# Turning the query and key stacks of an attention stage by transposing DMAs instead of TensorE

**Trace summary.** The page is one execution under the profiler, slowest core; times in us unless marked ns, Lnnn a source line. Parts: engine busy times, 40 slices in busy tenths (PEclk is TensorE's granted clock), DMA queues, the critical chain, the costliest instruction groups (busy, mean ns, idle before and its releaser), DMA issues. The chain is left out here.

```text
span 1565.8 us, 39102 instructions
## 1 busy us (share of the span) xinstructions
PE 1280.0 (82%) x13563; PEld 904.7 (58%) x13563; DVE 1134.0 (72%) x2916; ACT 901.9 (58%) x1858; POOL 750.9 (48%) x1002
## 2 busy tenths in 40 slices
PE   6999999967888888642999867877888898998697
PEld 3777777753444444341666535655666666766565
DVE  4888888854666666471445756999989999999644
ACT  5777777724556566320222235777777787887442
POOL 0344433342444444468724625666666656565312
PEclk9999999986999999755999988999999999999889
DMA  6344444233000000001423310000000000000011
GB/s 189 62 89 87 87 87 87 54 61 135 8 7 10 7 7 0 2 19 50 112 59 84 81 33 13 10 18 9 15 11 12 5 9 5 5 0 2 15 48 34
DMA packets 122258, 63.73 MB, mean 41 GB/s; under 512 B 92947, under 2 KB 114196, under 8 KB 122134
## 3 DMA queue, kind: packets, MB, share of 16 engines
q1 hardware_dynamic: 114102, 40.16, 11.2%
q0 software_dynamic: 6464, 16.79, 3.8%
q10 hardware_dynamic: 1568, 5.11, 0.8%
HBM read 18.38 MB, written 16.52 MB: 22 GB/s over the span
## 5 line engine op out<-in xcount | busy, mean ns | idle before, releaser
L217 POOL TENSOR_TENSOR a_onhl<-a_on,a_onhl 128x384 f16<-128x384 f32 (+1 forms) x96 | 90.2, 944 | 210.8 <-ACT a_onhl L392 210.7
L1787 POOL TENSOR_TENSOR c_ogl<-c_og,c_ogh 128x256 f16<-128x256 f32 x128 | 90.9, 710 | 182.7 <-ACT c_ogh L2032 182.7
L915 ACT ACTIVATE b_probs<-b_ps_st 128x384 f32<-128x384 f32 x256 | 112.2, 493 | 57.7 <-PE b_ps_st L800 54.2
L1797 POOL TENSOR_SCALAR_AFFINE_SELECT c_sc<-c_sc 128x1024 f16<-128x1024 f16 x128 | 145.3, 1135 | 0.0
L2094 DVE SCALAR_TENSOR_TENSOR c_sc<-c_ps_sc,c_sc 128x384 f16<-128x384 f32 x256 | 129.9, 548 | 18.7 <-ACT c_sc L2017 18.4
L2017 ACT ACTIVATE c_sc<-c_ps_sc 128x384 f16<-128x384 f32 x256 | 112.9, 500 | 52.7 <-PE c_ps_sc L1899 52.3
L1479 ACT ACTIVATE m_hh<-m_ps_h 128x512 f16<-128x512 f32 x78 | 46.6, 597 | 166.8 <-PE m_ps_h L1390 164.2
L1897 PE MATMUL c_ps_sc<-c_qT,c_kT 64*128 64x256 f32 x512 | 92.5, 432 | 42.8 <-DVE c_sc L2094 42.1
L1607 DVE SCALAR_TENSOR_TENSOR m_hl<-m_ps_h,m_hh 128x512 f16<-128x512 f32 x78 | 53.9, 691 | 101.2 <-ACT m_hh L1479 99.7
L975 DVE TENSOR_REDUCE b_negmax<-b_ps_sc 128x4 f16<-128x512 f32 (+1 forms) x128 | 116.8, 958 | 11.1 <-PE b_ps_sc L779 11.1
L1914 PE MATMUL c_ps_att<-c_vh,c_sc 128*128 128x65 f16 x1536 | 94.0, 196 | 32.3 <-POOL c_sc L1797 30.3
(11 more groups left out here) (329 smaller groups left out, 4598.2 us busy)
## 6 DMA issues: line engine op xcount, KB each, us to landing
moe_rows<-b_zeros ACTq DMA_DIRECT2D x2, 2496.0 KB, 11.9
moe_out<-fin_tiles SPq DMA_DIRECT2D x78, 64.0 KB
a_piece<-in_L_ffn_W_dram POOLq DMA_DIRECT2D x8, 512.0 KB, 5.8
a_x_in<-in_L_attn_x_dram SPq DMA_DIRECT2D x16, 128.0 KB, 5.5
out_dram<-d_final POOLq DMA_DIRECT2D x8, 256.0 KB, 2.7
b_x_in<-x_all SPq DMA_DIRECT2D x14, 128.0 KB, 2.0
c_x_in<-x_all SPq DMA_DIRECT2D x14, 128.0 KB, 2.0
a_piece<-in_L_attn_w_qkv_dram POOLq DMA_DIRECT2D x3, 512.0 KB, 5.7
```

What stands on the lines that cost most here:

```text
L217: nc.gpsimd.tensor_tensor(onhl[:, p, t, 1, m0 * P:m1 * P], on[:, n % 2, 0:(m1 - m0) * P], onhl[:, p, t, 0, m0 * P:m1 * P], ALU.subtract).t ...
L915: nc.scalar.activation(probs[:, g % 2, hh, :], ps_st[hh % 2][:, 0:SC], ACT.Exp, scale=EXP_SCALE)\
L1787: nc.gpsimd.tensor_tensor(ogl[:, p, :, at], og[:, m % 2, :, :], ogh[:, p, :, at], ALU.subtract)\
L1797: nc.gpsimd.affine_select(out=diag, in_=diag, compare_op=ALU.is_ge, fill=0.0, base=0, pattern=[[0, 4], [0, 2], [1, P]], channel_multiplier ...
```

**Timings so far.**

| what | value |
|---|---|
| median of 3 runs | 1558.73 us (1558.1 to 1566.39) |
| profiled execution, own time | 1567.48 us |
| its span | 1565.8 us |
| mean granted TensorE clock | 0.923 |
| TensorE matmul busy, whole span | 1280.0 us (82%) |
| VectorE busy | 1134.0 us (72%) |
| ScalarE busy | 901.9 us (58%) |
| GpSimd busy | 750.9 us (48%) |
| stretch 500 to 560 us: TensorE, VectorE, ScalarE, GpSimd busy | 51.96, 41.26, 35.00, 27.63 of 60 us |

**Reference program.**

```python
def _L0_ffn_ref(x, Wq, Wk, Wv, gate_W, W1, b1, W2, b2, ln1_g, ln1_b, ln2_g, ln2_b):
    ...
    q = jnp.einsum('btd,hdf->bhtf', x, Wq)
    k = jnp.einsum('btd,hdf->bhtf', x, Wk)
    v = jnp.einsum('btd,hdf->bhtf', x, Wv)
    wei = jnp.einsum('bhtf,bhsf->bhts', q, k) * d ** (-0.5)
    mask = jnp.tril(jnp.ones((t, t), bool))
    wei = jnp.where(mask, wei, -jnp.inf)
    wei = jax.nn.softmax(wei, axis=-1)
    attn = jnp.einsum('bhts,bhsf->bhtf', wei, v)
    attn = attn.transpose(0, 2, 1, 3).reshape(b, t, d)
    y = x + layernorm(attn, ln1_g, ln1_b)
    ...
```

**Change tried.** The turns of both stacks leave TensorE, with the copies out of PSUM on ScalarE and VectorE. In their place SyncE issues two transposing DMAs per batch, from SBUF to SBUF, once the low parts of both stacks are there. `qs` and `ks` become two buffers each, and the memsets of their fixed columns twice as large; a turned stack is ordered by row tile, then group. The writes into a stack wait for the transposes of two batches before. At the start, the x turn and the first projection of batch 1 come ahead of the first scores.

```diff
-    qs = c.sb("b_qs", [P, TT, G * HH, CH], F16)
-    ks = c.sb("b_ks", [P, TT, G * HH, CH], F16)
-    qsT = c.sb("b_qsT", [P, 2, G, N], F16)
-    ksT = c.sb("b_ksT", [P, 2, G, N], F16)
+    qs = c.sb("b_qs", [P, 2, TT, G * HH, CH], F16)
+    ks = c.sb("b_ks", [P, 2, TT, G * HH, CH], F16)
+    qsT = c.sb("b_qsT", [P, 2, TT, G, P], F16)
+    ksT = c.sb("b_ksT", [P, 2, TT, G, P], F16)
...
+            def turn_stacks(b, p):
+
+                sp.wait_ge(lo_ready, 2 * b + 2)
+                if b > 1:
+                    sp.wait_ge(st_ready, (b - 1) * G * HH)
+                for src, dst, ready in ((qs, qsT, qsT_ready), (ks, ksT, ksT_ready)):
+                    sp.dma_start_transpose(dst[:, p, :, :, :].rearrange("p t g q -> p (t g) q"),
+                                           src[:, p, :, :, :].rearrange("p t h c -> p (t h c)")).then_inc(ready, 16)
+
             load(2, 0)
             load(3, 1)
-            with sp.Fori(1, B // 2 - 1) as i:
-                for p in range(2):
-                    b = 2 * i + p
+            sp.wait_ge(slots_set, 14)
+            turn_stacks(0, 0)
+            for b in range(B - 1):
+                if 2 <= b < B - 2:
                     sp.wait_ge(x_turned, b + 1)
-                    load(b + 2, p)
+                    load(b + 2, b % 2)
+                turn_stacks(b + 1, (b + 1) % 2)
...
-            nc.gpsimd.memset(qs[:, :, :, MROW:CH], 0.0).then_inc(slots_set, 1)
-            nc.gpsimd.memset(ks[:, :, :, MROW + 1:CH], 0.0).then_inc(slots_set, 1)
-            nc.gpsimd.memset(ks[:, :, :, MROW:MROW + 1], 1.0).then_inc(slots_set, 1)
+            nc.gpsimd.memset(qs[:, :, :, :, MROW:CH], 0.0).then_inc(slots_set, 1)
+            nc.gpsimd.memset(ks[:, :, :, :, MROW + 1:CH], 0.0).then_inc(slots_set, 1)
+            nc.gpsimd.memset(ks[:, :, :, :, MROW:MROW + 1], 1.0).then_inc(slots_set, 1)
...
-            def turn_stack(b, slot, stack):
-
-                if stack is qs:
-                    pe.wait_ge(lo_ready, 2 * b + 2)
-                else:
-                    pe.wait_ge(qsT_ready, b + 1)
-                for g in range(G):
-                    for t in range(TT):
-                        last = nc.tensor.transpose(side_h[:, g * N + t * P:g * N + (t + 1) * P],
-                                                   stack[:, t, g * HH:(g + 1) * HH, :].rearrange("p h c -> p (h c)"),
-                                                   identh[:, :])
-                last.then_inc(stacks_turned, 1)
-
...
                 if g == 0:
-                    pe.wait_ge(qsT_ready, b + 1)
-                    pe.wait_ge(ksT_ready, b + 1)
+                    pe.wait_ge(qsT_ready, 16 * (b + 1))
+                    pe.wait_ge(ksT_ready, 16 * (b + 1))
...
-                    if g == 1 and next1:
-                        turn_stack(b + 1, 1 - p, qs)
                     if g == 2 and not first:
                         if next1:
-                            pe.wait_ge(ksT_ready, b + 2)
+                            pe.wait_ge(lo_ready, 2 * b + 4)
                         turn_back(b - 1, 0)
...
-                    if g == 1 and next1:
-                        turn_stack(b + 1, 1 - p, ks)
...
             pe.wait_ge(slots_set, 14)
-            turn_stack(0, 0, qs)
-            turn_stack(0, 0, ks)
-            scores(0, 0, 0)
+            pe.wait_ge(lo_ready, 2)
             turn_x(1, 1)
             qkv(1, 0)
+            scores(0, 0, 0)
...
                 act.wait_ge(qkv_made, 2 * b + t + 1)
+                if t == 0 and not (isinstance(b, int) and b < 2):
+                    act.wait_ge(qsT_ready, 16 * (b - 1))
+                    act.wait_ge(ksT_ready, 16 * (b - 1))
...
-            def q_rows(b, p):
-                act.wait_ge(stacks_turned, 2 * b + 1)
-                nc.scalar.copy(qsT[:, p, :, :].rearrange("p g n -> p (g n)"), side_h).then_inc(qsT_ready, 1)
...
-                    if g == 1 and next1:
-                        q_rows(b + 1, 1 - p)
...
-            def k_rows(b, p):
-                dve.wait_ge(stacks_turned, 2 * b + 2)
-                nc.vector.tensor_copy(ksT[:, p, :, :].rearrange("p g n -> p (g n)"), side_h).then_inc(ksT_ready, 1)
...
-                    if g == 1 and next1:
-                        k_rows(b + 1, 1 - p)
...
-            k_rows(0, 0)
             dve.wait_ge(slots_set, 14)
+            x_lo(1)
+            qkv_lo(1, 1, 0)
             row_max(0, 0)
-            x_lo(1)
-            qkv_lo(1, 0)
```

More of the change, by code:

```diff
@@ L585, in stage_b_attention @@
     ps_side = c.ps("b_ps_side", [P, BANK])
-    side_h = ps_side[:, :].bitcast(F16)
     ps_mx = ps_st[0][:, SC:BANK].bitcast(F16)
@@ L598, in stage_b_attention @@
     lo_ready = c.sem("b_lo_ready")
-    stacks_turned = c.sem("b_stacks_turned")
     qsT_ready = c.sem("b_qsT_ready")
@@ L778, in scores @@
                         r0 = CH * hh
-                        last = nc.tensor.matmul(ps_sc[:, hh, c0:c1], qsT[r0:r0 + CH, p, g, t * P:(t + 1) * P],
-                                                ksT[r0:r0 + CH, p, g, 0:c1 - c0], start=False, stop=True,
+                        last = nc.tensor.matmul(ps_sc[:, hh, c0:c1].rearrange("p (s q) -> p s q", q=P), qsT[r0:r0 + CH, p, t, g, :],
+                                                ksT[r0:r0 + CH, p, 0:t + 1, g, :], start=False, stop=True,
                                                 skip_group_check=True)
@@ L798, in scores_t @@
                     nc.tensor.matmul(bank[:, 0:SC].rearrange("p (j t) -> p j t", t=P)[:, 0:3:2, :],
-                                     ksT[r0:r0 + CH, p, g, 0:P], qmT[r0:r0 + CH, g % 2, :], start=True, stop=True)
-                    nc.tensor.matmul(bank[:, P:N], ksT[r0:r0 + CH, p, g, P:N], qmT[r0:r0 + CH, g % 2, P:N],
+                                     ksT[r0:r0 + CH, p, 0, g, :], qmT[r0:r0 + CH, g % 2, :], start=True, stop=True)
+                    nc.tensor.matmul(bank[:, P:N], ksT[r0:r0 + CH, p, 1, g, :], qmT[r0:r0 + CH, g % 2, P:N],
                                      start=True, stop=True).then_inc(st_ready, 1)
@@ L894, in qkv_hi @@
                 act.wait_ge(qkv_made, 2 * b + t + 1)
+                if t == 0 and not (isinstance(b, int) and b < 2):
+                    act.wait_ge(qsT_ready, 16 * (b - 1))
+                    act.wait_ge(ksT_ready, 16 * (b - 1))
                 src = ps_side[:, 0:SC].rearrange("p (j h f) -> p j h f", j=3, f=F)
                 pair = [P, G * HH, 2, F]
-                nc.scalar.mul(qs[:, t, :, 0:2 * F].rearrange("p h (j f) -> p h j f", f=F),
+                nc.scalar.mul(qs[:, p, t, :, 0:2 * F].rearrange("p h (j f) -> p h j f", f=F),
                               src[:, 0, :, :].unsqueeze(2).broadcast_to(pair), 1.0 / 512)
-                nc.scalar.mul(ks[:, t, :, 0:CH].rearrange("p h (j f) -> p h j f", f=F)[:, :, 0:3:2, :],
+                nc.scalar.mul(ks[:, p, t, :, 0:CH].rearrange("p h (j f) -> p h j f", f=F)[:, :, 0:3:2, :],
                               src[:, 1, :, :].unsqueeze(2).broadcast_to(pair), 1.0 / 64)
@@ L944, in _ @@
             qkv_hi(0, 0, 1)
-            q_rows(0, 0)
             x_hi(1)
@@ L957, in x_lo, with qkv_lo @@
                 nc.vector.tensor_tensor(xTl[:, :], ps_side[:, 0:N], xTh[:, :], ALU.subtract).then_inc(xTl_ready, 1)
-            def qkv_lo(b, t):
+            def qkv_lo(b, p, t):
                 dve.wait_ge(hi_ready, 2 * b + t + 1)
                 src = ps_side[:, 0:SC].rearrange("p (j h f) -> p j h f", j=3, f=F)
-                nc.vector.scalar_tensor_tensor(qs[:, t, :, 2 * F:3 * F], src[:, 0, :, :], 1.0 / 512, qs[:, t, :, 0:F],
+                nc.vector.scalar_tensor_tensor(qs[:, p, t, :, 2 * F:3 * F], src[:, 0, :, :], 1.0 / 512, qs[:, p, t, :, 0:F],
                                                ALU.mult, ALU.subtract)
-                nc.vector.scalar_tensor_tensor(ks[:, t, :, F:2 * F], src[:, 1, :, :], 1.0 / 64, ks[:, t, :, 0:F],
+                nc.vector.scalar_tensor_tensor(ks[:, p, t, :, F:2 * F], src[:, 1, :, :], 1.0 / 64, ks[:, p, t, :, 0:F],
                                                ALU.mult, ALU.subtract).then_inc(lo_ready, 1)
-            def k_rows(b, p):
-                dve.wait_ge(stacks_turned, 2 * b + 2)
-                nc.vector.tensor_copy(ksT[:, p, :, :].rearrange("p g n -> p (g n)"), side_h).then_inc(ksT_ready, 1)
             def row_max(n, g):
@@ L982, in add_max @@
                 dve.wait_ge(max_turned, n + 1)
-                nc.vector.tensor_tensor(qmT[:, g % 2, :], ps_mx, qsT[:, p, g, :], ALU.add).then_inc(qmT_ready, 1)
+                nc.vector.tensor_tensor(qmT[:, g % 2, :].rearrange("p (t q) -> p t q", q=P),
+                                        ps_mx.rearrange("p (t q) -> p t q", q=P), qsT[:, p, :, g, :], ALU.add).then_inc(qmT_ready, 1)
             def divide(b, t):
@@ L1021, in batch @@
                     if g == 0 and next1:
-                        qkv_lo(b + 1, 1)
+                        qkv_lo(b + 1, 1 - p, 1)
                     if g == 3 and next2:
```

(13 more changed lines are left out.)

**Effect.** Change in run time: -0.92%.

| | before | after |
|---|---|---|
| median, 15 runs each | 1562.2 us | 1547.74 us |
| range of the runs | 1558.1 to 1569.16 | 1542.23 to 1555.93 |
| profiled execution, own time | 1567.48 | 1553.31 |
| its span | 1565.8 | 1551.3 |
| start of the stage after attention and routing (first scores there) | 946.1 | 928.4 |

The ratio is 0.9908, with a 95% interval of 0.9893 to 0.9924: 0.92% faster, or 14.5 us between the medians. The two profiled executions differ by as much, and the table says where: 17.7 us are gained when the next stage begins, and that stage, whose code is the same, is 3.2 us longer in this one execution (519.6 against 516.4). Of the 17.7 us, 0.8 were there before the changed stage began (its first DMA was issued at 345.37 instead of 346.15), in code that is the same too.

A forecast was written before the change was run, and what follows sets the result against it. The prediction took the ring between TensorE, VectorE and ScalarE as the bound, no engine being full. Fifteen batches at 1.1 us gave 16.5, less 1.5 at the start: 15 us off 1558.7, stated as 1543.5 us, range 1529 to 1560.

The forecast's parts named there:

- What paces the stage: Changed stage, about 347 to 658 us: no engine is full; a ring between TensorE, VectorE and ScalarE paces each group.
- The size per batch: Changed stage: a gain of 0.7 to 1.6 us per batch, 1.1 likeliest, 16.5 us over fifteen batches.
- The reason for not gaining the full 1.6: Second group: TensorE waits between score-product halves for the previous group's probabilities, from GpSimd only at about 533.86, hiding some gain.
- The query side: Second group: without TensorE's 0.62 us query turns and ScalarE's copy, exponentials start up to 1.1 us earlier.
- The key side: Second group's end: key turns off TensorE and VectorE's 0.69 us copy gone before the next sum, up to 0.5 us more.
- The slack of the DMAs: From complete stacks to next batch's scores: 9 us, in which both transposes should land after 5 to 6 us.
- The way to a slower kernel: Transposes run serially at 6.2 us each, end 3.4 us late, cost net 2.3 us per batch: about 1593 us; slower, chance 0.12.
- The start: Start of the changed stage: first scores come 1 to 2 us later, once, since nothing hides the first pair.
- The total: Whole kernel: 16.5 less 1.5, so 15 us off 1558.7; predicted 1543.5 us, chance of faster 0.73.

**Why the prediction was right in its total, and where its steps missed.**

**The main cause** is that the query stack's turn and copy stood one behind the other inside the ring that paces the attention stage (row maxima, their turn, the sum into qmT, score products, exponentials; four steps a batch): TensorE's turns ahead of the score products, and ScalarE's copy of 1.01 us ahead of the exponentials. With them put back alone, exponentials began 2.17 us after the sum into qmT in place of 0.80, that step of the batch went from 3.18 to 4.11 us, and the kernel took 1559.75 us, or 0.9965 of the time before, against 0.9908 for the whole change. With the query stack alone on a DMA the kernel took 0.9886: no less than the whole gain.

**What paces the stage: right.** The prediction took the ring of row maxima, sum, score products and exponentials for the limit, and not any engine's busy share. The step that held the turns went from 4.93 to 3.18 us at full clock, more than the 1.24 us of TensorE's time removed (two turns of 0.62), because the copies and hand-overs went too. With the turns put back alone and nothing copied, the step was 3.85 us: TensorE's time is 0.67 of the 1.75 us, the copies and hand-overs the rest.

**The size per batch: 1.1 forecast, 1.2 measured** (18.26 to 17.06 us, mean of the twelve middle batches), within 0.7 to 1.6. That the figures agree is in part luck: the next paragraph has two errors in it that cancel.

**The reason for not gaining the full 1.6: wrong.** It was to be TensorE's wait for GpSimd's mask inside the same step. The wait came (0.45 us in one batch), yet the step's mean fell by 1.87 us, more than the prediction's most. What was lost came later, in steps that the prediction left as they were: the third step grew from 5.13 to 5.37 us, paced by VectorE's divisions and variance, and the fourth from 5.00 to 5.45. Of the fourth's growth, 0.13 us is there at full clock (4.88 to 5.01); the rest goes with the clock, at 0.50 (1.2 GHz) for some 3 us in ten of twelve batches, against three before. The mean granted clock of the ring fell from 0.95 to 0.88. This is not one execution alone: over the whole kernel it was 0.913 to 0.923 in fifteen runs of the changed kernel, and 0.926 to 0.928 in four with the keys back on TensorE. The Trainium skill, "TensorE: Matmul & The Clock Gate", section "A second HAM failure mode: psum-queue depth-cycling", describes a TensorE whose clock swings between its two levels in a kernel that cycles through PSUM banks. The trace agrees as far as the swing goes, 0.50 and 1.00 in a ring in which TensorE is busy 224 of 258 us; but filling its longest pause, in the fourth group, with products only moved the falls (clock 0.88 again, 0.9909 of the time before), and with the keys back on TensorE pauses of the same 0.8 us were there in all twelve batches and the clock fell in two. So the runs here don't show the cause.

**The query side, "up to 1.1 us": right at full clock.** With the queries' turn and copy put back alone, a full-clock batch took 17.49 us against 16.57, 0.92 more.

**The key side, "up to 0.5 us more": right at full clock, nothing in the time.** With the keys' turn and copy put back alone, the step with the turns grew by 0.65 us, the third step gave 0.24 back, and a full-clock batch was 0.41 us longer; but the clock stayed at 0.95, the mean batch was 17.04 us, and the kernel took 0.9886 of the time before (0.9862 to 0.9910). Moving the keys to a DMA as well gained nothing that was measured.

**The slack of the DMAs: right.** The transposes land 3.2 us after issue (median). The pair was sized at 5 to 6 us and takes 4.5 from the complete stacks to the keys' landing, 2.6 us ahead of the turn of the maxima behind which they are read. The slack itself shrank from the forecast's 9 us to 7.1, as the steps in it became shorter. The way to a slower kernel, a landing behind that slot, did not happen: after the first scores of the stage none waited for a DMA. The Trainium skill, "DMA: Bandwidth & Descriptors", section "Rules for kernel authors", says to issue a DMA early, compute, and wait on its semaphore late, so that its fixed cost overlaps; the trace agrees, with 3.2 us of landing inside 7.1 us from stacks to use.

**The start, "1 to 2 us later since nothing hides the first pair": wrong.** The change also sets the x turn and the first projection of batch 1 ahead of the first scores, and they fill the wait for the first pair up to a rest of 1.70 us. From the stage's first DMA to the first sum into qmT it took 15.36 us, against 17.30 before. The first batch then gave 1.4 us back (20.56 against 19.17): TensorE was still at half clock in its last group, with products of the values at 1.08 us in place of 0.64. So start and first batch together gained 0.5 us, where the forecast had 1.5 of loss and 1.1 of gain for the two.

**The total: near, with some luck.** The forecast was 15 us off the time before. In the profiled executions the start and the first batch gained 0.5 us, the fourteen batches behind it 15.3, what lies between the first sum of the last batch and the next stage 1.1, and the part ahead of the changed stage 0.8: 17.7 in all, of which the stage behind lost 3.2 in code that is the same. That leaves 14.5 us, as between the medians. The prediction's own sum ends at 1543.7 us, not 1543.5, and its batch of 18.8 us was one of 18.26. Its time lies 4.2 us under the measured 1547.74, and 3.5 of that is the kernel before, 1558.7 in three runs and 1562.2 in fifteen.

**What to carry to other kernels.**

Where engines hand work round in a ring, price an auxiliary step by how long it holds up the next member of the ring, not by its engine's busy time: here 1.01 us of ScalarE ahead of the exponentials, behind 0.62 of TensorE, was most of the gain, and the like work on VectorE at the end of the same group cost 0.41 us of a full-clock batch and nothing that was measured in the whole time. The DMA that does the same job more slowly held nobody up here, since 3.2 us of landing fitted into 7.1 us between making and use; look up both times first. And measure the granted clock of the stage before and after: here the shorter ring ran at 0.88 in place of 0.95, and gave part of its gain back.

**What the runs showed of the hardware.**

- A transposing DMA of 128x1024 f16 within SBUF held the queue for 1.23 us (queries) or 1.34 (keys) and landed after 3.2, all medians, against 1.86 and 4.3 for 128x2048. In the changed kernel the slowest landing was 7.6 us, and the longest time on the queue 4.69 us, at 366.6, in the first batch, some 11 us after the 5 MB of zeros for the routing buffers were issued.
- The granted clock of the same ring was 0.95 in the kernel before, with the keys back on TensorE and with turns added that nobody reads, 0.92 with the queries back, and 0.88 in the changed kernel and with extra products in the fourth group. TensorE was busy 232, 218, 232, 233, 224 and 238 us of it, in this order, so more TensorE work did not go with a higher clock in any simple way.
